# Reordering the head of a feature-interaction network: small tables, first weights, then layer 1's weights in two halves

**Profile.** The page is one execution under the profiler, slowest core; times in us unless marked ns, Lnnn a source line. Parts: engine busy times, 40 slices in busy tenths (PEclk is TensorE's granted clock), DMA queues, the critical chain, the costliest instruction groups (busy, mean ns, idle before and its releaser), DMA issues.

```text
span 1314.0 us, 22890 instructions
## 1 busy us (share of the span) xinstructions
PE 1260.3 (96%) x6027; PEld 1029.3 (78%) x6027; DVE 1160.9 (88%) x3682; ACT 816.3 (62%) x2502; POOL 975.9 (74%) x965
## 2 busy tenths in 40 slices
PE   3699999999999999999999999999999999999998
PEld 3466776788878888788887888878887888878886
DVE  7699999999889988999889998899989998899970
ACT  2567866675566755667556765667556675566543
POOL 7588788878788688877888788886878865465640
PEclk8799999999999999999999999999999999999999
DMA  6451232213221231213322132211312123120201
GB/s 197 117 152 38 56 83 63 54 23 87 57 58 44 45 88 40 59 30 70 70 48 59 24 85 62 56 50 30 91 43 61 37 57 79 39 55 24 36 1 17
DMA packets 107429, 78.30 MB, mean 60 GB/s; under 512 B 52337, under 2 KB 80145, under 8 KB 107221
## 3 DMA queue, kind: packets, MB, share of 16 engines
q1 hardware_dynamic: 95456, 71.18, 21.5%
q0 software_dynamic: 9408, 2.43, 2.1%
q10 hardware_dynamic: 2434, 3.23, 0.9%
HBM read 16.24 MB, written 4.94 MB: 16 GB/s over the span
## 4 chain that ended last, share of the span: by engine, by line
PE 82%; DVE 7%; POOL 4%; issue 2%; ACT 2%; DVEq 0%; POOLq 0%; ACTq 0%
PE u_ps L620 56%; PE x_ps L595 10%; PE post_ps L649 5%; PE post_ps L640 5%; DVE parts L975 4%; PE post_ps L659 2%; POOL parts L366 2%; PE post_ps L667 1%; DVE z_lo L859 1%; POOL xg L478 1%; DVE z_ps L868 1%; PE post_ps L536 1%; ACT parts L831 1%; DVE parts L971 1%; PE u_ps L640 1%
## 5 line engine op out<-in xcount | busy, mean ns | idle before, releaser
L975 DVE SCALAR_TENSOR_TENSOR parts<-u_ps,xp,parts 128x128 f32<-128x128 f32 x2816 | 779.8, 341 | 75.9 <-PE u_ps L620 69.4
L831 ACT ACTIVATE parts<-u_ps,xp 128x128 f32<-128x128 f32 x1920 | 551.9, 372 | 368.2 <-PE u_ps L620 364.6
L366 POOL TENSOR_TENSOR parts<-parts 128x1024 f32<-128x1024 f32 x508 | 621.3, 1223 | 195.5 <-ACT parts L831 107.6
L620 PE MATMUL u_ps<-w_hi,x_hi 128*128 128x512 f32 (+1 forms) x1280 | 557.2, 435 | 5.3 <-DVE parts L975 3.4
L620 PE MATMUL u_ps<-w_hi,x_lo 128*128 128x512 f32 (+1 forms) x1280 | 497.0, 388 | 0.0
L620 PE MATMUL u_ps<-w_lo,x_hi 128*128 128x512 f32 (+1 forms) x1280 | 495.7, 387 | 0.0
L478 POOL DMA_INDIRECT xg<-tbl,ids_all x294 | 282.3, 960 | 91.4 <-issue 61.7
L620 PEld LDWEIGHTS u_ps<-w_hi,x_hi 128*128 128x128 f32 x1280 | 241.8, 189 | 66.3 <-DVE parts L975 22.5
L620 PEld LDWEIGHTS u_ps<-w_hi,x_lo 128*128 128x128 f32 x1280 | 240.3, 188 | 49.2
L620 PEld LDWEIGHTS u_ps<-w_lo,x_hi 128*128 128x128 f32 x1280 | 242.5, 189 | 39.0
L760 ACT ACTIVATE z_hi<-z_ps 117x512 fp32r<-117x512 f32 (+1 forms) x217 | 131.0, 604 | 61.4 <-DVE z_ps L868 56.0
(11 more groups left out here) (106 smaller groups left out, 632.6 us busy)
## 6 DMA issues: line engine op xcount, KB each, us to landing
x_rot<-xt SPq DMA_DIRECT2D x620, 78.0 KB
x2r<-x SPq DMA_DIRECT2D x256, 32.0 KB
xg<-tbl,ids_all POOLq DMA_INDIRECT x294
x_rows<-xp SPq DMA_DIRECT2D x8, 320.0 KB, 4.2
blk<-x_rows SPq DMA_DIRECT2D x128, 20.0 KB
w_twice<-L_rec_f SPq DMA_DIRECT2D x2, 760.5 KB
wt_sb<-W_top SPq DMA_DIRECT2D x1, 768.0 KB, 5.6
w_twice<-L_rec_f SPq DMA_DIRECT2D x2, 370.5 KB
```

The costliest lines, as they stand in the source:

```text
L366: eng.tensor_tensor(s[:, to:to + count], s[:, to:to + count], s[:, of:of + count], ALU.add).then_inc(add_step, 1)
L620: last = pe.matmul(out, x1[:, q % 2, r * P:(r + 1) * P], w[:, cols], start=(k == 0), stop=(k == 2))
L831: act.activation(parts[:, i % 2, features_of(True, i, u) + k, :], u_ps[s % RING][:, k * M:(k + 1) * M], ACT.Copy, scale=xp[:, j % 2, i, f: ...
L975: dve.scalar_tensor_tensor(acc, prod, x0, acc, ALU.mult, ALU.add).then_inc(dve_part, 1)
```

**Starting point.**

| | before |
|---|---|
| time, median of 3 runs | 1319.01 us (1316.86 to 1319.09) |
| time of the profiled execution | 1316.82 us |
| its span | 1314.0 us |
| TensorE (PE) matmul busy | 1260.3 us, 96% |
| VectorE (DVE) busy | 1160.9 us, 88% |
| GpSimd (POOL) busy | 975.9 us, 74% |
| ScalarE (ACT) busy | 816.3 us, 62% |
| first matmul of layer 1 starts at | 57.80 us |
| share of engine time in the chain that ended last | PE 82%, DVE 7%, POOL 4% |

**Task.**

```python
e = jnp.stack([tbl_f[ids[:, f]] for f in range(39)], axis=1)   # 1024 x 39 x 16
x0 = xk = e
outs = []
for W in (f0, f1, f2):          # 39*39 x 128, 128*39 x 128, 128*39 x 128
    z = jnp.einsum('bfd,bgd->bfgd', x0, xk).reshape(b, f * g, d)
    xk = jnp.einsum('bpd,pm->bmd', z, W)
    outs.append(xk)
z = jnp.sum(jnp.concatenate(outs, axis=1), axis=-1)
h = jnp.maximum(jnp.concatenate([z, dense_ctx], axis=1) @ W_top1 + b_top1, 0.0)
h = jnp.maximum(h @ W_top2 + b_top2, 0.0)
y = h @ W_top3
```

**Modification.** The sync engine's queue now loads a third of the small tables, ScalarE's queue two thirds. The copies of layer 0's weights in DRAM are both written in long runs, and the exchange of the indices moves to the reads of `vb`. Layer 1's weights are loaded after that by the sync engine's queue, in two halves of five banks with a semaphore each. The low part of a bank is taken as the staged weights minus the high part in SBUF, where before a second copy of the high part in PSUM was read. Layer 0's weights are split first, then the first half of layer 1's, then `permute(0, 0)` runs; the second half is split between the steps of the first quad's chain (before `copy_xt(1)` on ScalarE; after the third product and after the last on VectorE). The rotated x0 (`xr`) lies in `blk` and no longer in the tile of the staged weights. The small tables are taken in triples of the same size; where their numbers are evenly spaced one instruction serves three of them, and the pick compares and multiplies in one instruction.

The diff, cut to its core:

```diff
+W1_PARTS = (range(0, 5), range(5, 10))
...
+TRIPLES = ((2, 16, 30), (10, 13, 38), (21, 22, 23), (31, 33, 35), (5, 17, 29), (3, 14, 24))
...
-        small = sorted((f for f in range(F) if tables[f].shape[0] <= SMALL_ROWS * SMALL_PER), key=lambda f: tables[f].shape[0])
+        small = [f for triple in TRIPLES for f in triple]
...
-        xr = p2[:].rearrange("g f m -> g (f m)")[:, 0:CHUNKS * TQ * RPC * F].rearrange("g (c d p) -> g c d p", c=CHUNKS, d=TQ)
...
+        xr = blk_flat[:, 0:CHUNKS * TQ * RPC * F].rearrange("g (c d p) -> g c d p", c=CHUNKS, d=TQ)
...
-        w0_twice = nc.dram_tensor("w0_twice", (2, F, 2 * F, M), FP32).ap()
+
+        w0_cols = nc.dram_tensor("w0_cols", (F, F + ROT - 1, M), FP32).ap()
+        w0_rows = nc.dram_tensor("w0_rows", ((F + ROT - 1) * F, M), FP32).ap()
...
+        even = [c - b == b - a for a, b, c in TRIPLES]
+        pick_steps = [1 + PICK + (1 if e else PICK) for e in even]
...
         def _(sp):
             sp.dma_start(ids_all[:, 0, :], ids[0:P, :]).then_inc(ids0_in, 16)
             sp.dma_start(ident[:], c_ident).then_inc(ident_in, 16)
-            load_small(sp, range(0, n_small, 2))
-
-            for mirrored in range(2):
-                src = w0.rearrange("(g f) m -> f g m" if mirrored else "(f g) m -> f g m", g=F)
-                for first, n in ((0, F), (F, ROT - 1)):
-                    sp.dma_start(w0_twice[mirrored, :, first:first + n, :], src[:, 0:n, :]).then_inc(w0_in, 16)
+
+            load_small(sp, range(0, n_small, 3))
+
+            src = w0.rearrange("(f g) m -> f g m", g=F)
+            sp.dma_start(w0_cols[:, 0:F, :], src).then_inc(w0_in, 16)
+            sp.dma_start(w0_cols[:, F:F + ROT - 1, :], src[:, 0:ROT - 1, :]).then_inc(w0_in, 16)
+            for first, n in ((0, F), (F, ROT - 1)):
+                sp.dma_start(w0_rows[F * first:F * (first + n), :].rearrange("(p r) m -> p (r m)", p=F),
+                             w0[0:F * n, :].rearrange("(p r) m -> p (r m)", p=F)).then_inc(w0_in, 16)
             sp.wait_ge(w0_in, 16 * 4)
-            for mirrored, dst in ((0, va), (1, vb)):
+            for flat, row, step, dst in ((w0_cols.rearrange("f g m -> (f g) m"), F + ROT, 1, va), (w0_rows, F + 1, F, vb)):
                 for r in range(RPC):
                     n = len(range(r, ROT, RPC))
-
-                    flat = w0_twice[mirrored].rearrange("f g m -> (f g) m")
-                    rows = bass.AP(tensor=flat.tensor, offset=flat.offset + r * M,
-                                   ap=[[(2 * F + 1) * M, F], [RPC * M, n], [1, M]])
+                    rows = bass.AP(tensor=flat.tensor, offset=flat.offset + r * step * M,
+                                   ap=[[row * M, F], [RPC * step * M, n], [1, M]])
                     sp.dma_start(dst[F * r:F * (r + 1), 0:n, :], rows).then_inc(v_in, 16)
             sp.dma_start(ids_all[:, 1:GROUPS, :], ids[P:B, :].rearrange("(j p) f -> p j f", p=P)).then_inc(ids_in, 16)
+            for k, banks in enumerate(W1_PARTS):
+                fs = slice(FPB * banks[0], min(F, FPB * (banks[-1] + 1)))
+                sp.dma_start(w1_stage[:, fs.start * M:fs.stop * M],
+                             w1[fs.start * M:fs.stop * M, :].rearrange("(f g) m -> g f m", g=M)).then_inc(w1_in[k], 16)
...
-            pe.wait_ge(w1_lo_ready, BANKS)
             transpose_x0(0)
...
-            load_small(act, range(1, n_small, 2))
-            act.dma_start(w1_stage, w1.rearrange("(f g) m -> g f m", g=M)).then_inc(w1_in, 16)
+            load_small(act, [i for i in range(n_small) if i % 3])
...
-            act.wait_ge(w1_in, 16)
-            for u in range(BANKS):
-                fs = bank_features(u)
-                cols, n = slice(fs[0] * M, (fs[-1] + 1) * M), len(fs) * M
-                reach(act, w1_lo_ready, u - RING + 1)
-                act.activation(w1_hi[:, cols], w1_stage[:, cols], ACT.Copy).then_inc(w1_hi_ready, 1)
-                act.activation(u_ps[u % RING][:, 0:n].bitcast(F32R), w1_stage[:, cols], ACT.Copy).then_inc(w1_bank_ready, 1)
+
+            def w1_high(k):
+                act.wait_ge(w1_in[k], 16)
+                for u in W1_PARTS[k]:
+                    fs = bank_features(u)
+                    cols = slice(fs[0] * M, (fs[-1] + 1) * M)
+                    act.activation(w1_hi[:, cols], w1_stage[:, cols], ACT.Copy).then_inc(w1_hi_ready, 1)
+
             act.wait_ge(v_prep, CHUNKS + 2)
             for c in range(CHUNKS):
                 last = act.activation(v_hi[0:rows_of(c), c, :], vs[0:rows_of(c), c, :], ACT.Copy)
             last.then_inc(v_hi_ready, 1)
+            w1_high(0)
             permute(0, 0)
-            act.wait_ge(w1_lo_ready, BANKS)
+            act.wait_ge(block_ready, PICKS)
             act.wait_ge(xp_ready, 1)
             for c in XR_ACT[:2]:
                 rotate_x0(lambda out, x: act.activation(out, x, ACT.Copy), c).then_inc(xr_act, 1)
                 if c == XR_ACT[0]:
                     copy_xt(0)
+            w1_high(1)
             copy_xt(1)
...
+                        act.wait_ge(rot0_ready, CHUNKS)
...
-            dve.tensor_copy(ids_f, ids_all[:, 0, :]).then_inc(onehot_step, 1)
+            for n, (a, b, c) in enumerate(TRIPLES):
+                if even[n]:
+                    dve.tensor_copy(ids_f[:, PICK * n:PICK * (n + 1)], ids_all[:, 0, a:c + 1:b - a]).then_inc(onehot_step, 1)
+                else:
+                    for k, f in enumerate((a, b, c)):
+                        dve.tensor_copy(ids_f[:, PICK * n + k:PICK * n + k + 1], ids_all[:, 0, f:f + 1]).then_inc(onehot_step, 1)
             dve.wait_ge(counted, 2 * len(row_no) + 1)
-            dve.wait_ge(onehot_step, 1)
-            for i, f in enumerate(small):
-                dve.tensor_scalar(not_before[:, i, :], row_no[per[i]], ids_f[:, f:f + 1], None, ALU.is_le).then_inc(onehot_step, 1)
-            dve.wait_ge(onehot_step, n_small + 1)
+            dve.wait_ge(onehot_step, ONEHOT_STEPS - len(row_no) - 1)
+            for q in row_no:
+                i, n = per.index(q), per.count(q)
+                dve.tensor_tensor(not_before[:, i:i + n, :], row_no[q].unsqueeze(1).broadcast_to([P, n, SMALL_ROWS + 1]),
+                                  ids_f[:, i:i + n].unsqueeze(2).broadcast_to([P, n, SMALL_ROWS + 1]), ALU.is_le).then_inc(onehot_step, 1)
+            dve.wait_ge(onehot_step, ONEHOT_STEPS - 1)
             dve.tensor_tensor(onehot, not_before[:, :, 0:SMALL_ROWS], not_before[:, :, 1:SMALL_ROWS + 1],
                               ALU.subtract).then_inc(onehot_step, 1)
-            for n in range(PICKS):
+
+            def pick_rows(n):
+
                 q, w = per[PICK * n], widths[PICK * n]
                 bank = small_banks[(TURNS + n) % len(small_banks)][:, 0:PICK * w].rearrange("p (i w) -> p i w", w=w)
-                mask = q_mask[:, 0:PICK * q].rearrange("p (i q) -> p i q", q=q)
                 rows = picked_q[:, 0:PICK * q * D].rearrange("p (i q d) -> p i q d", q=q, d=D)
-                done = n * PICK_STEPS
+                done = sum(pick_steps[:n])
                 dve.wait_ge(block_ready, n + 1)
                 reach(dve, pick_step, done)
-                dve.tensor_copy(first_row, bank[:, :, w - 1]).then_inc(pick_step, 1)
+                dve.tensor_tensor(in_block, ids_f[:, PICK * n:PICK * (n + 1)], bank[:, :, w - 1], ALU.subtract).then_inc(pick_step, 1)
                 dve.wait_ge(pick_step, done + 1)
                 for k in range(PICK):
-                    f = small[PICK * n + k]
-                    dve.tensor_scalar(mask[:, k, :], q_no[:, 0:q], first_row[:, k:k + 1], ids_f[:, f:f + 1],
-                                      ALU.add, ALU.is_equal).then_inc(pick_step, 1)
+                    dve.scalar_tensor_tensor(rows[:, k], q_no[:, 0:q].unsqueeze(2).broadcast_to([P, q, D]), in_block[:, k:k + 1],
+                                             bank[:, k, 0:q * D].rearrange("p (q d) -> p q d", d=D),
+                                             ALU.is_equal, ALU.mult).then_inc(pick_step, 1)
                 dve.wait_ge(pick_step, done + 1 + PICK)
-                dve.tensor_tensor(rows, bank[:, :, 0:q * D].rearrange("p i (q d) -> p i q d", d=D),
-                                  mask.unsqueeze(3).broadcast_to([P, PICK, q, D]), ALU.mult).then_inc(pick_step, 1)
-                dve.wait_ge(pick_step, done + 2 + PICK)
-                for k in range(PICK):
-                    f = small[PICK * n + k]
-                    dve.tensor_reduce(xg[:, D * f:D * (f + 1)], rows[:, k].rearrange("p q d -> p d q"), AX.X, ALU.add).then_inc(pick_step, 1)
-            for u in range(BANKS):
-                fs = bank_features(u)
-                cols, n = slice(fs[0] * M, (fs[-1] + 1) * M), len(fs) * M
-                dve.wait_ge(w1_bank_ready, u + 1)
-                dve.tensor_tensor(w1_lo[:, cols], w1_stage[:, cols], u_ps[u % RING][:, 0:n], ALU.subtract).then_inc(w1_lo_ready, 1)
+                a, b, c = TRIPLES[n]
+                if even[n]:
```

(44 more changed lines are left out.)

**After the run.** The edit hardly moved the run time (-0.19%).

The changed kernel took 1313.76 us (median of 16 runs, 1312.98 to 1318.21) against 1316.52 us before (16 runs): the ratio is 0.9981, with a 95% interval of 0.9974 to 0.9988. By the ratio that is about 2.5 us sooner (2.8 us between the two medians), where 8.5 us had been forecast; the time lies inside the stated range.

What follows compares the result with a forecast made beforehand. TensorE was taken as the bound from about 58 us, behind a head timed by its waits. The permutation 9 us sooner (43.0 - 34), less about 0.5 for imperfect waits, gave 8.5 us: 1310.5 us, between 1307 and 1315.

Steps and rivals of the forecast that it cites:

- the head: Stretch ahead of about 58 us, where TensorE becomes the bound; said to be timed only by its own chain of waits.
- what the first layer-1 matmul gains reaches the end whole: From the first layer-1 product (57.80 us) on, TensorE bounds, so time gained there should reach the end whole.
- the landing of the gathered rows, 33.72 us: Gather of x0's rows, there at 33.72 us; the change was said to leave it alone.
- the forecast of 34 us: First permutation of x0, held only by the gather, was to start at about 34 us instead of 43.02.
- The split of the first half: First half of layer 1's weights, ahead of the permutation: split expected done by about 33 us.
- The order: Order of weight loads and copies, not the gathered rows, was said to hold the first permutation until 43.02 us.
- 26 had been forecast: First weights, reaching VectorE at 39.67 us before, were expected by about 26 us.
- its pause: ScalarE's 3.06 us idle before its copy at 49.41 us; the second half's 3.1 us was to fit there.
- The feared way to no gain: Second half of layer 1's weights lands at 47 us, ScalarE's copy moves to about 50; 1319.5 us; no change 0.07.

**Why the prediction was wrong.**

The direction was right and the mechanism on TensorE's side mostly so; the size was over three times too large (8.5 us forecast, about 2.5 us measured). That the time lies in the range of 1307 to 1315 us is luck: the range was set from the 1319.01 us of three runs and stood for a gain of 4 to 12 us, while 16 runs of the kernel before gave 1316.52 us.

**The main cause: two chains lead out of the head, and only one was counted.** The prediction took TensorE as the bound from about 58 us on, so that what the first layer-1 matmul gains reaches the end whole. This is the step that failed: in the kernel before, the chain of waits already went over to VectorE at 60.15 us and to GpSimd at 98.23 us. The matmul gained 57.80 - 52.44 = 5.4 us. The other chain is GpSimd's: its three copies of x0, then the gathers of the next group at 1.25 us each, then the adds of the first tile, and VectorE waits for these adds two tiles later. That chain gained only 71.33 - 69.14 = 2.2 us, and the tiles of x2 kept that lead to the end (2.1 us at tile 0, 2.4 us at tile 120). VectorE's waits for GpSimd between 50 and 150 us grew from 1.6 to 4.9 us. With 18 of these gathers left out of both kernels the changed one was 5.2 us faster (1310.06 against 1315.28 us), with them about 2.5 us: the missing part of what TensorE had gained was lost to GpSimd's chain. That VectorE's own load swallowed it is ruled out, as in either kernel its work is the same with and without these gathers.

So the forecast lost about 3 us ahead of layer 1, whose matmuls came 5.4 and not 8.5 us sooner, and about 3 us more behind it, to GpSimd's chain.

**Why that chain gained so little.** In the kernel before, GpSimd had its copies done early (2.83 us from 33.72) and then waited 8.11 us for ScalarE's permutation, the instruction that came forward. After, it waited for the rows themselves until 37.00, and its own copies and 0.80 us stood ahead of the first gather at 40.78 instead of 44.67: 3.9 us gained where ScalarE's permutation gained 6.0. After that it lost 1.7 us of these to longer gathers.

**The gather was not left alone.** The second step that failed: the prediction took the landing of the gathered rows, 33.72 us, as given, since the change does not touch the gathers. They landed at 36.96 us, 3.2 us later, although GpSimd had issued the last of them sooner (30.11 us against 30.89). The stretch of 4 us in which they landed before, and were still under way after (stretch, its us, busy us of PE, PEld, DVE, ACT and POOL with the number of instructions, then granted clock, DMA share, GB/s), before and then after:

```profile
30.00:34.00 4.00, 0.00 (x0) 0.00 (x0) 3.79 (x9) 4.00 (x9) 1.81 (x3) 0.50 0.36 92
```

```profile
30.00:34.00 4.00, 0.00 (x0) 0.00 (x0) 2.34 (x10) 3.28 (x11) 0.94 (x1) 0.50 1.06 282
```

The loads that moved behind the first weights kept the DMA engines full just then, with a share of 1.06 where it had been 0.36. With the second half of layer 1's weights and the MLP's weights held until the rows were there, these landed at 33.86 us, and GpSimd's first add came 3.2 us sooner. The Trainium skill ("DMA: Bandwidth & Descriptors", section "Issuing engines are not separate DMA queues") says that DMAs of different engines run on the same 16 DMA engines and interleave; this case's trace agrees, with 5.94 us of idle time on GpSimd behind its last gather where it had been 1.89.

Of the 3 us by which the permutation missed the forecast of 34 us, the late rows are only a part. The split of the first half, forecast to be done by about 33 us, lasted on ScalarE until 32.22 + 2.71 = 34.93 us, and with the loads held and the rows there at 33.86 us the permutation still came only at 35.91 us, and the first matmul of layer 1 at 53.00 us, no sooner than the 52.44 us of the changed kernel.

**The points that held.** The order was what kept the permutation back: it came from 42.92 to 36.96 us. Layer 0's weights were in use at 28.71 us instead of 39.67 (26 had been forecast), and the first half of layer 1's weights was split before the rows arrived, if only just (on VectorE at 33.50 + 3.09 = 36.59 us). The second half cost ScalarE 2.58 us, which fitted its pause (3.06 us before, of which 1.23 were left). The feared way to no gain, a second half that lands at 47 us, did not happen: ScalarE took it at 40.24 us without waiting.

**Subtractions that fit a pause of VectorE still held up GpSimd.** The prediction put the subtractions of the second half at nothing, and VectorE did take them in its pauses. But the gather that ran beside three of them took 3.02 us instead of 0.94; in the execution with these late subtractions left out none of the next group's first 21 gathers took more than 0.97.

**What to carry to other kernels.**

Before the gain of a shortened head is carried to the end, list every engine whose queue starts from it, and ask for each when its first instruction can begin and what stands ahead of the first thing another engine needs; the chain that comes last after the change is the one that counts, and a chain that gains less than the others can become it. A transfer that the change does not touch has no fixed landing time: see what the DMA engines will be doing when it is due. Work that fits a pause of VectorE may still lengthen what GpSimd runs beside it.

**What the runs showed of the hardware.**

A GpSimd gather that otherwise takes 0.94 us took 3.02 us beside VectorE's subtractions of 128x512 with both operands in SBUF (three of them from 49.07 us). Three of GpSimd's 128x468 copies took 2.99 us in the changed kernel and 6.66 us when five such subtractions began at the same time (37.06 and 37.31 us), the first of them 4.61 us by itself; VectorE's own copies of 128x468 followed the subtractions at 40.07 us, and the share of each is not separated. It holds the other way round: five subtractions took 5.42 us instead of 3.09 when GpSimd's copies began with them (33.86 and 33.95 us). In the kernel before, where the low parts were formed from a copy in PSUM, GpSimd's copies took 2.83 us beside them. The Trainium skill ("SBUF — State Buffer", section "Who interferes with whom") says that a VectorE instruction with two SBUF inputs contends with a GpSimd instruction that reads SBUF, which agrees with the copies. It infers that such a `tensor_tensor` does not hold up the writing of DMA descriptors; the gathers here were held up all the same, by up to 2.1 us, and the measurement decides for this kernel's indirect gathers, whose indices lie in SBUF.
